# Gated delta rule layer on eight cores: scan in WY form, decays by matmul, inverse put together in PSUM

## The diff under test

- Decays: GpSimd multiplies an upper triangle of ones by g (`masked_decays`), a matmul with another triangle gives the log decays in PSUM, and ScalarE takes the exponential of four units in one instruction, for two heads at once (`exp_pair`). The row sums, their DRAM copy and `load_rows` are gone.
- The scan: `inv` times `v` and the negated state weights (`wt`, from `kg` and `inv`) times the state are summed in PSUM; `residual` is gone.
- The inverse: its blocks are written by matmuls into two PSUM banks and copied out whole; the DMAs of `place` are gone. The diagonal blocks come by a matmul too.
- Norms of q and k by a one-column matmul of squares; q is no longer transposed; v is scaled on VectorE.
- `kw`, `kg` and the gating are made on GpSimd.
- The order of work on each engine is new, and spans more steps. The loads of the FFN weights move to SyncE's queue.

```diff
-        STEPS = range(-2, NK + 2)
+        STEPS = range(-6, NK + 6)
...
-            def load_rows(h):
-                if h == 0:
-                    sp.wait_ge(rows_stored, 32)
-
-                sp.wait_ge(g_done, counts(h)(4))
-                sp.dma_start(sums_row[:, :, :, :].rearrange("p k u t -> p k (u t)"),
-                             g_rows[:, h * U * C:(h + 1) * U * C].unsqueeze(0).to_broadcast([P, 2, U * C])).then_inc(rows_in, 16)
...
-                for rows in BLOCKS:
-                    sp.dma_start(bq[rows, :, :], bmat[h % 2][rows, :, rows]).then_inc(diag_in, 16)
...
-                for rows in BLOCKS[:2]:
-                    sp.dma_start(invT[rows, :, rows], xqT[h % 2][rows, :, :]).then_inc(half_in, 16)
-                for rows in BLOCKS[2:]:
-                    sp.dma_start(inv[h % 2][rows, :, rows], xq[h % 2][rows, :, :]).then_inc(half_in, 16)
-                for rows in BLOCKS[:2]:
-                    sp.dma_start(inv[h % 2][rows, :, rows], xq[h % 2][rows, :, :]).then_inc(inv_in, 16)
...
+            def norms(h, j):
...
+                for i in range(0 if j else C0, NC_):
+                    at = NORM + i if j else NORM + NC_ + i - C0
+                    done = nc.tensor.matmul(ps[PROJ_BANK[0]][:, at:at + 1], conv[:, j, i * C:(i + 1) * C], cst[:, ONES:ONES + 1],
+                                            start=True, stop=True)
...
+            def decays(h, g):
...
+                nc.tensor.matmul(bank[:, :], cst[:, AFTER:AFTER + P], gm[h % 2][:, g * NC_:(g + 1) * NC_, :].rearrange("p u t -> p (u t)"),
+                                 start=True, stop=False)
+                nc.tensor.matmul(bank[:, C0 * C:NC_ * C].rearrange("p (u t) -> p u t", t=C), ident,
+                                 cst[:, FUTURE:FUTURE + P].unsqueeze(1).to_broadcast([P, NO, C]), start=False, stop=True).then_inc(dec_ps, 1)
+
+            def diagonal_blocks(h):
+                pe.wait_ge(b_done, counts(h)(2) + 2)
+                for rows in BLOCKS:
+                    done = nc.tensor.matmul(ps[K_BANK][rows, 0:U * Q], cst[rows, IDENT + rows.start:IDENT + rows.stop], bmat[h % 2][rows, :, rows],
+                                            start=True, stop=True)
+                done.then_inc(bq_ps, 1)
...
+            def place_diagonal(h):
...
+                for n, bank in enumerate(INV_BANK):
+                    to = ps[bank][:, :].rearrange("p (u t) -> p u t", t=C)
+                    us = slice(n * NC_, (n + 1) * NC_)
+                    for rows in BLOCKS:
+                        nc.tensor.matmul(to[rows, :, rows], cst[rows, IDENT + rows.start:IDENT + rows.stop], xq[h % 2][rows, us, :],
+                                         start=True, stop=True)
+                    for k in (1, 3):
+                        nc.tensor.matmul(to[BLOCKS[k], :, BLOCKS[k - 1]], zeros[BLOCKS[k], 0:Q], xq[h % 2][BLOCKS[k], us, :], start=True, stop=True)
+                    done = nc.tensor.matmul(to[H:P, :, 0:H], zeros[H:P, 0:H], zeros[H:P, 0:H].unsqueeze(1).to_broadcast([H, NC_, H]),
+                                            start=True, stop=True)
+                done.then_inc(diag_ps, 1)
...
+            def state_weights(h, g):
...
+                for i in range(1, NC_):
+                    done = nc.tensor.matmul(ps[INV_BANK[g]][:, (i - 1) * C:i * C], kg[:, g, i - 1, :], inv[h % 2][:, g * NC_ + i, :],
                                             start=True, stop=True)
+                done.then_inc(wt_ps, 1)
...
             def read_state(h, i):
...
+                pe.wait_ge(wt_done, c(2) + 2)
+                pe.wait_ge(st_done, c(5) + 2 * i - 1)
+                solve(h, i)
                 for g in range(REP):
+                    done = nc.tensor.matmul(ps[SCAN][:, g * P:(g + 1) * P], wt[:, g, i - 1, :], state[:, g * P:(g + 1) * P],
+                                            start=False, stop=(g == REP - 1))
                 done.then_inc(u_ps, 1)
...
             def exp_decay(h, g):
...
-                for i in range(NC_):
-                    u = g * NC_ + i
-                    done = nc.scalar.activation(decay[:, u, :], log_d[:, u, :], ACT.Exp, bias=col(h, NLO, u))
-                done.then_inc(decay_done, 1)
+                nc.scalar.activation(decay[h % 3][:, g * NC_:(g + 1) * NC_, :].rearrange("p u t -> p (u t)"), ps[INV_BANK[g]][:, :],
+                                     ACT.Exp).then_inc(decay_done, 1)
...
-            def residual(h, i):
...
-                for g in range(REP):
-                    u = g * NC_ + i
-                    nc.vector.scalar_tensor_tensor(resid[:, g * P:(g + 1) * P], ps[SCAN][:, g * P:(g + 1) * P],
-                                                   col(h, NGAM, u), v[h % 2][:, u, :], ALU.mult, ALU.add).then_inc(r_done, 1)
...
+                nc.gpsimd.tensor_tensor(gm[h % 2][:, g * NC_:(g + 1) * NC_, :], cst[:, UPTO:UPTO + P].unsqueeze(1).to_broadcast([P, NC_, C]),
+                                        g_all[:, at:at + NC_].unsqueeze(2).to_broadcast([P, NC_, C]), ALU.mult).then_inc(gm_done, 1)
```

More of the change, by code:

```diff
@@ L156, in layer_block @@
         inv128 = sb("inv128", [P, UO])
-        sums_row = sb("sums_row", [P, 2, U, C])
-        log_d = sb("log_d", [P, U, C])
-        decay = sb("decay", [P, U, C])
+        zeros = sb("zeros", [P, H])
+        gm = [sb(f"gm{k}", [P, U, C]) for k in range(2)]
+        decay = [sb(f"decay{k}", [P, U, C]) for k in range(3)]
         decay_b = sb("decay_b", [P, U, C])
@@ new lines, in q_products @@
+            def q_products(h):
+                c = counts(h)
+                if h == 0:
+                    pe.wait_ge(comb_out, 1)
+                pe.wait_ge(o_done, counts(h - 1)(NO))
+                pe.wait_ge(mixed_done, c(4) + 2)
+                for i in range(C0, NC_):
+                    cs = slice(i * C, (i + 1) * C)
+                    at = (i - C0) * C
+                    done = nc.tensor.matmul(ps[QK_BANK][:, at:at + C], qkT[h % 2][:, 1, cs], qkT[h % 2][:, 0, cs], start=True, stop=True)
+                done.then_inc(qk_ps, 1)
@@ new lines, in state_weights, with solve @@
+            def state_weights(h, g):
+                c = counts(h)
+                pe.wait_ge((inva_done, invb_done)[g], c(1) + 1)
+                pe.wait_ge(kg_done, c(2) + g + 1)
+                for i in range(1, NC_):
+                    done = nc.tensor.matmul(ps[INV_BANK[g]][:, (i - 1) * C:i * C], kg[:, g, i - 1, :], inv[h % 2][:, g * NC_ + i, :],
+                                            start=True, stop=True)
+                done.then_inc(wt_ps, 1)
+            def solve(h, i):
+                c = counts(h)
+                if i == 0:
+                    if h == 0:
+                        pe.wait_ge(prod_done, FT)
+                        pe.wait_ge(silu_done, FT)
+                    pe.wait_ge(inva_done, c(1) + 1)
+                    pe.wait_ge(invb_done, c(1) + 1)
+                    pe.wait_ge(v_done, c(2) + 2)
+                    pe.wait_ge(st_done, c(5))
+                    pe.wait_ge(upd_done, c(4))
+                for g in range(REP):
+                    done = nc.tensor.matmul(ps[SCAN][:, g * P:(g + 1) * P], inv[h % 2][:, g * NC_ + i, :], v[h % 2][:, g * NC_ + i, :],
+                                            start=(g == 0), stop=(i == 0 and g == REP - 1))
+                if i == 0:
+                    done.then_inc(u_ps, 1)
@@ L685, in _ @@
             for s in STEPS:
[L686 to L698 removed]
+                if s == 0:
+                    norms(0, 1)
@@ new lines, in _ @@
+                if live(s - 2):
+                    read_state(s - 2, 3)
+                if s == 1:
+                    merge_x(0, 1)
+                if live(s - 2):
+                    query_state(s - 2, 3)
+                if live(s - 1) and s > 1:
+                    merge_x(s - 1, 1)
+                if live(s) and s > 0:
+                    norms(s, 1)
+                if live(s):
+                    k_by_token(s)
+                if s == 0:
+                    norms(0, 0)
+                if s == 1:
+                    join_w(0)
@@ L731, in _ @@
+                if live(s - 2):
+                    attend(s - 2, 3)
+                if live(s - 1) and s > 1:
+                    join_w(s - 1)
                 if s == 0:
                     hidden(11)
-                if s == NK:
-                    down(0, 3)
+                if s == 17:
+                    down(1, 0)
+                if live(s - 1):
+                    place_diagonal(s - 1)
                 if s == 0:
@@ L737, in _ @@
                 if live(s - 1):
-                    add_to_state(s - 1, 1)
-                if s == NK:
-                    down(0, 4)
-                if live(s):
-                    k_products(s, 0)
-                if s == NK:
-                    down(0, 5)
-                    down(1, 0)
+                    join_x(s - 1)
+                if live(s) and s > 0:
+                    norms(s, 0)
+                if s == 17:
```

(342 more changed lines are left out.)

1055 lines of the change are left out of this document (448 added, 607 removed).

## What the kernel has to compute

```python
x  = hidden_states                     # 4 x 512 x 256
xn = layernorm(x)
mixed = silu(causal_conv4(xn @ W_qkv)) # q, k: 16 heads x 128; v: 32 heads x 128
beta  = sigmoid(xn @ W_b)
g     = -exp(A_log) * softplus(xn @ W_a + dt_bias)
q, k  = l2norm(q) * 128**-0.5, l2norm(k)   # each repeated for two v heads
def step(S, t):                        # S: 128 x 128 per v head
    S = S * exp(g[t])
    S = S + beta[t] * outer(k[t], v[t] - k[t] @ S)
    o[t] = q[t] @ S
s = (rmsnorm(o) * norm_w * silu(xn @ W_z)) @ W_out
x + s * silu(moe(xn) + shared_ffn(xn)) # 8 experts, top 2
```

## Where the time went without the edit

| what | value |
|---|---|
| time, 3 runs | 731.38, 733.51, 770.31 us; median 733.51 |
| profiled execution | span 769.0 us on its slowest core (712.1 to 769.0 over the cores) |
| PE busy | 570.1 us (74%), 7887 matmuls |
| DVE busy | 427.5 us (56%) |
| ACT busy | 338.5 us (44%) |
| POOL busy | 235.9 us (31%) |
| chain that ended last | PE 36%, DMA 22%, POOL 11%, SP's queue 10%, DVE 10% |
| DMA `sums_row<-g_rows` | 16 issues of 1024 KB, 10.5 us to landing (median); 18% of the chain |

### One profiled run, no edit

The page is one execution under the profiler, slowest core; times in us unless marked ns, Lnnn a source line. Parts: engine busy times, 40 slices in busy tenths (PEclk is TensorE's granted clock), DMA queues, the critical chain, the costliest instruction groups (busy, mean ns, idle before and its releaser), DMA issues.

```text
span 769.0 us, 20321 instructions; the slowest of 8 cores (712.1 to 769.0 us)
## 1 busy us (share of the span) xinstructions
PE 570.1 (74%) x7887; PEld 422.3 (55%) x7887; DVE 427.5 (56%) x1125; ACT 338.5 (44%) x1004; POOL 235.9 (31%) x328
## 2 busy tenths in 40 slices
PE   2487687488597877768676877777677887788694
PEld 2265555365375655556454655565555565566583
DVE  2355456376565664747455654747457475768212
ACT  2244436255453644444544534544445464543202
POOL 1024124061514233343424042433434243422100
PEclk9998989599987999989899898999899799999797
DMA  8622044511505050704124060506031312210200
GB/s 206 228 63 88 3 109 90 112 52 39 92 10 121 4 126 2 126 3 104 27 51 79 9 122 2 128 3 120 9 84 47 81 49 51 80 41 9 53 1 14
DMA packets 62810, 50.67 MB, mean 66 GB/s; under 512 B 45417, under 2 KB 51451, under 8 KB 62331
## 3 DMA queue, kind: packets, MB, share of 16 engines
q1 hardware_dynamic: 61419, 42.69, 25.3%
q10 hardware_dynamic: 1296, 6.69, 2.9%
HBM read 43.72 MB, written 0.40 MB: 57 GB/s over the span
## 4 chain that ended last, share of the span: by engine, by line
PE 36%; DMA 22%; POOL 11%; SPq 10%; DVE 10%; issue 7%; ACT 3%; POOLq 0%; DVEq 0%; ACTq 0%
DMA sums_row<-g_rows 18%; PE rps L480 6%; PE rps L677 4%; DMA w_in<-in_w_in 3%; POOL log_d L1575 3%; PE rps L529 3%; PE rps L546 3%; PE rps L538 3%; SPq L346 3%; SPq L348 2%; POOL log_d L1583 2%; PE rps L439 2%; PE rps L452 2%; SPq L344 2%; PE rps L619 2%
## 5 line engine op out<-in xcount | busy, mean ns | idle before, releaser
L480 PE MATMUL rps<-xnT,w_in 128*128 128x512 f32 (+1 forms) x256 | 131.7, 644 | 11.8 <-DMA w_in<-in_w_in 11.4
L1276 DVE SCALAR_TENSOR_TENSOR conv<-rps,w_in,conv 128x509 f32<-128x509 f32 (+2 forms) x192 | 129.7, 676 | 17.7 <-ACT conv L908 13.1
L908 ACT ACTIVATE conv<-rps,w_in 128x512 f32<-128x512 f32 x64 | 40.5, 633 | 106.2 <-PE rps L480 106.2
L1648 POOL TENSOR_TENSOR o_t<-o_sq,q_mean 128x4 f32<-128x4 f32 x16 | 3.2, 201 | 251.1 <-ACT o_squares L997 251.1
L480 PEld LDWEIGHTS rps<-xnT,w_in 128*128 128x128 f32 x256 | 50.9, 221 | 44.4 <-issue 29.1
L978 ACT ACTIVATE upd<-rps 128x256 f32<-128x256 f32 x64 | 24.7, 386 | 104.5 <-PE rps L619 104.5
L1575 POOL TENSOR_TENSOR log_d<-sums_row,prep 128x1024 f32<-128x1024 f32 x16 | 30.3, 1896 | 125.0 <-DMA sums_row<-g_rows 125.0
L1593 POOL TENSOR_TENSOR decay_b<-decay,beta_k 128x512 f32<-128x512 f32 x32 | 33.2, 1039 | 110.7 <-DVE beta_k L1291 103.9
L529 PE MATMUL rps<-b_rows,cst 128*128 128x448 f32 x32 | 22.5, 796 | 47.7 <-POOL b_rows L1608 47.7
L619 PEld LDWEIGHTS rps<-resid,inv 128*128 128x128 f32 x192 | 31.6, 215 | 34.2 <-DVE resid L1391 18.3
L1382 DVE COPY inv<-rps 64x512 f32<-64x512 f32 x16 | 10.9, 682 | 67.8 <-PE rps L584 67.8
(11 more groups left out here) (187 smaller groups left out, 1370.8 us busy)
## 6 DMA issues: line engine op xcount, KB each, us to landing
sums_row<-g_rows SPq DMA_DIRECT2D x16, 1024.0 KB, 10.5
w_in<-in_w_in SPq DMA_DIRECT2D x16, 520.0 KB, 6.2
w_z<-in_w_z SPq DMA_DIRECT2D x16, 256.0 KB, 4.8
w_out<-in_w_out SPq DMA_DIRECT2D x16, 256.0 KB, 4.2
wd<-in_ffn_down ACTq DMA_DIRECT2D x1, 2176.0 KB, 26.5
bq<-bmat SPq DMA_DIRECT2D x64, 32.0 KB, 2.1
inv<-xq SPq DMA_DIRECT2D x64, 32.0 KB, 2.3
wg<-comb_rows SPq DMA_DIRECT2D x10, 128.0 KB, 8.4
```

The lines of the kernel that those rows point to most:

```text
L480: done = nc.tensor.matmul(ps[PROJ_BANK[j]][:, 0:T - t0], w_in[h % 2][:, k * 4 * P + j * P:k * 4 * P + (j + 1) * P], xnT[:, k, t0:T], start ...
L908: nc.scalar.activation(conv[:, j, span(j)], src, ACT.Copy, scale=w_in[h % 2][:, TAPS + j * KC + KC - 1:TAPS + (j + 1) * KC]).then_inc(conv ...
L1276: nc.vector.scalar_tensor_tensor(dst, src, w_in[h % 2][:, k:k + 1], dst, ALU.mult, ALU.add).then_inc(tap_done, 1)
```

## On the chip

The kernel now needs 20.6% more time.

The changed kernel takes 885.97 us (median of 4 runs, 882.46 to 919.13). Against the kernel before the ratio is 1.206, 95% interval 1.197 to 1.215: a fifth slower. The ratios leave out runs in which one die ran slower than the other, which leaves two runs of the kernel before to each ratio, 731.38 and 733.51 us here, 757.08 and 764.45 us in the next three comparisons and 733.42 and 743.28 us in the last two, so that the time per head is the surer measure between experiments.

What follows compares the result with a forecast made beforehand. The prediction took a loop through DMA, not an engine, to bound the kernel; 7.0 - 4.3 - 3.1 - 1.8 = -2.2 us per head, 35 us in 16 heads, from 733.5 us gave 700 us, between 668 and 738.

Steps and rivals of the forecast that it cites:

- The wait for the block rows: TensorE's wait at the spread of the 8-row blocks, behind the row-sum load; its removal was to save 4.3 us per head.
- hand-offs: Hand-offs of residual and placed blocks; their removal was to save perhaps 1.8 us per head.
- TensorE becomes the limit: Work put on TensorE makes it the limit: some 4,150 added columns per head, 7.0 us at 1.7 ns a column.
- the decays: Part of the columns added on TensorE: 1,536 columns per head.
- the state weights: Part of the columns added on TensorE: 768 columns per head.
- norms and diagonal blocks: Part of the columns added on TensorE: about 600 columns per head.
- TensorE keeps its full rate: No half rate after the wait: about 3.1 us per head saved in the spread, the output projection and a solve.
- The sum: Added columns less the three savings, per head: 7.0 - 4.3 - 3.1 - 1.8 = -2.2 us, 35 us in 16 heads.
- The way I named to the other side: Columns come in full, and TensorE, behind longer hand-offs, keeps some 4 us of wait and the half rate: about 755 us.

## Looking back

### Why the prediction was wrong

I forecast 700 us, faster by some 35 us; measured were 885.97 us, ratio 1.206.

**The main cause is a detail of the inverse that the prediction did not price.** The last step of the inverse joins its two halves. Before, it was two calls of 8 matmuls, each 64 x 64 with 64 columns, 1.11 us a call. The change splits each into two of 32 columns, one with 64 rows in and one with 32, and issues the two tile shapes in alternation: 16 matmuls at 0.23 us, 3.65 us a call at full rate. That is 5.1 us a head, and more at half rate. Three runs show it. This split alone, put into the kernel before, made it 1.151 times as long (876.03 us). The same matmuls with the two shapes grouped brought the changed kernel from 885.97 to 802.68 us, and from 48.97 to 43.66 us a head. With the split undone and all else of the change kept, the changed kernel took 728.65 us, 38.69 us a head, 0.989 of the kernel before.

Two prices add up. A change of shape costs 0.10 us (0.23 against 0.13 us a matmul). And a 32-column matmul of this kind takes 0.13 us where a 64-column one takes 0.14, so splitting by columns doubles the time even without alternation; the split with the shapes grouped made the kernel before 4% slower (1.8% to 6.2%). The Trainium skill, TensorEngine Tiling (Array Packing), section Tiling Modes, states that changing the tiling mode, and not just the tile, drains TensorE. The 0.23 against 0.13 us agrees with it.

**Step by step:**

- *The wait for the block rows goes, worth 4.3 us a head, and hand-offs go, worth perhaps 1.8 us.* The mechanism is right: the chain is 90% TensorE, and the waits that it has left come to 10.2 us in 8 heads. The size of the wait was not that of the kernel at its median. The 34.1 us in 8 heads were read on core 0, which took 769.0 us; on core 7 of the same execution, at 738.6 us, that wait is 3.9 us in 340 us, 0.4 us a head. That the sum of what went still came near the forecast is luck: all idle time of TensorE fell from 6.6 us a head on core 7 to 1.3 us, so 5.3 us, with many short waits in place of the one.
- *TensorE becomes the limit, with added work of 4,150 columns at 1.7 ns, 7.0 us a head.* TensorE is the limit, busy for 93% of the span. The large parts were sized well: the decays take 0.86 + 0.43 us for each value head, 2.6 us, as counted; the state weights 1.34 us against 1.3. The step failed in its pricing by columns: the calls on the halves had been entered at the columns of before, so at nothing, and cost 5.1 us more. This is the term that decided the outcome. The norms were also too small in the sum: norms and diagonal blocks were put at 600 columns, 1.0 us, and the matmuls of one column for the norms alone take 0.98 + 0.54 us a head.
- *TensorE keeps its full rate once the wait is gone, 3.1 us a head.* This step failed too. The mean granted clock from 250 to 670 us is 0.83, against 0.93 before (core 7; 0.91 on core 0). With two levels, 1.0 and 0.5, that is (1 - 0.83) / 0.5 x 48.97 = 16.6 us a head at 1.2 GHz, against (1 - 0.93) / 0.5 x 38.85 = 5.4 us. I had read the half rate as the trail of the wait. In the changed kernel the clock falls with TensorE busy for 2.00 of 2.00 us, in the middle of the alternating matmuls. With the split undone the mean is 0.96, or 3.1 us a head at half rate. A stretch at half rate is lost for about half of its length, so even then the clock gives back about 1.2 us a head and not 3.1, an estimate from the means 0.93 and 0.96.
- *The sum, -2.2 us a head.* Measured was 48.97 - 38.85 = +10.1 us. Undoing the split took 48.97 - 38.69 = 10.3 us off again: 5.1 us are the calls at full rate, and the other 5.2 us are put down to the longer stretches at half rate, as the rest of the subtraction. The way I named to the other side, a kept wait and 755 us, did not occur.
- *The rest of the change.* Without the split it is worth 1.2% (0.3% to 2.0%, with two runs of the kernel before in the ratio), not the 4.6% forecast (33.5 of 733.5 us). TensorE's busy time is 37.4 us a head against 32.2 us on core 7 before, and its idle time 1.3 us against 6.6: what the removed waits gave is spent on the added columns.

### What to carry to other kernels

Price small matmuls by the count and the tile shape, not by columns: here 64 and 32 columns cost the same, and a one-column matmul on a 128 x 128 operand still took 0.25 us (6 in 0.98 + 0.54 us). Keep matmuls of one tile shape together; where a loop issues two shapes in turn, split the loop, or pad the operand so that one shape does (three more copies on VectorE, at 59% busy, bought 10.3 us a head). Read the price of a wait on a core whose time is near the median that the forecast starts from: the slowest core of the profiled execution (769.0 us) gave 4.3 us a head where another (738.6 us) gave 0.4. A profile with TensorE 93% busy does not say that there is too much work: look for records whose spacing is above that of the same columns elsewhere, and for stretches with PEclk at 0.5.

### What the runs showed of the hardware that was not expected

- Alternating 64-row and 32-row tiles takes 0.23 us a matmul at full rate and 0.35 at half rate, grouped 0.13 and 0.23: the alternation costs about 0.1 us a change at either rate. The two shapes overlap in their rows, and no run separates the one from the other. 32 x 32 matmuls that change their place each time, but not their shape, took 0.75 us for 32.
- The granted clock can fall while TensorE is busy by the profile. In the changed kernel it goes from 1.00 to 0.50 between 402 and 404 us, after at least 4 us with PE busy throughout, and it falls in the same place in every head from 300 to 600 us. The Trainium skill, TensorE: Matmul & The Clock Gate, section What's actually happening, says that the gate is set by how busy the PE has been recently. The busy time of the profile was 2.00 of 2.00 us there, so by itself it did not tell that a fall was coming. Whether the small tiles, the alternation or something else ahead of the fall brings it about was not settled: undoing the split cut the time at half rate from 16.6 to 3.1 us a head, grouping the two shapes cut it to 7.9 us (a mean of 0.91 at 43.66 us a head), and moving a projection did not separate the causes.
